# Stacks of layer 1 in one tensor by five copies a head, and another placing of projections and norms

## The edit

The two tensors `stationary` and `moving`, filled by four copies each a head of 128 KB, become one tensor `stacks`, of the same size together, filled by five copies a head: three that carry 256 KB each and two of 128 KB. Beside that the tables place some tasks elsewhere: the projections and the turn of chunk 1 six places earlier, the turns of layer 0's input four and five places earlier, two projections of layer 0 five and one places earlier, layer 0's norm four to five places earlier, the addition of bo eight places later, two masks one and two places later. The splitting of layer 0's weights at the start is placed earlier too.

```diff
@@ -37,8 +37,8 @@
     ("q0", 1, 1, 1), ("k0", 1, 1, 3), ("v0", 1, 0, 6), ("out_proj", 0, 1, 7), ("v0", 1, 1, 8), ("finish", -2, 1, 9),
     ("h1_turn", 0, 0, 10), ("h1_turn", 0, 1, 12), ("mv", 0, 0, 14), ("mv", 0, 1, 15), ("mv", 0, 2, 16), ("mv", 0, 3, 18),
     ("q1", 0, 0, 19), ("k1", 0, 0, 20), ("n_turn", 0, 0, 25), ("finish", -1, 0, 30),
-    ("q1", 0, 1, 37), ("k1", 0, 1, 38), ("n_turn", 0, 1, 39), ("h0_turn", 2, 0, 40), ("h0_turn", 2, 1, 42),
-    ("out_proj", 1, 0, 43), ("q0", 2, 0, 45), ("k0", 2, 0, 46),
+    ("q1", 0, 1, 31), ("k1", 0, 1, 32), ("n_turn", 0, 1, 33), ("h0_turn", 2, 0, 36), ("h0_turn", 2, 1, 37),
+    ("q0", 2, 0, 40), ("out_proj", 1, 0, 43), ("k0", 2, 0, 45),
 )
@@ -48,18 +48,18 @@
     ("ln1_stats", 0, 1, 7), ("ln1_apply", 0, 1, 7),
     ("m_square", 0, 0, 14), ("m_square", 0, 1, 15), ("m_sums", 0, 0, 16), ("m_norms", 0, 0, 16), ("n_scale", 0, 0, 17),
     ("m_square", 0, 2, 17), ("m_square", 0, 3, 19), ("m_sums", 0, 1, 19), ("m_norms", 0, 1, 19), ("n_scale", 0, 1, 20),
-    ("add_bo", 1, 0, 33),
+    ("add_bo", 1, 0, 41),
     ("factors", -1, 0, 27),
-    ("ln0_stats", 2, 0, 30), ("ln0_apply", 2, 0, 30), ("ln0_stats", 2, 1, 32), ("ln0_apply", 2, 1, 32),
+    ("ln0_stats", 2, 0, 25), ("ln0_apply", 2, 0, 25), ("ln0_stats", 2, 1, 28), ("ln0_apply", 2, 1, 28),
     ("mask0", 2, 0, 27), ("mask1", 0, 0, 31), ("mask0", 2, 1, 34), ("mask1", 0, 1, 36),
-    ("mask0", 2, 2, 41), ("mask1", 0, 2, 44),
+    ("mask0", 2, 2, 42), ("mask1", 0, 2, 46),
     ("ln1_stats", 1, 0, 44), ("ln1_apply", 1, 0, 44),
 )
 FOLD_GCN, FOLD_GCN_B, FOLD_Q, FOLD_K, FOLD_QK_B = range(5)
 SPLITS = 4
-SPLITS_AT = ((0, 42), (1, 42), (2, 43))
+SPLITS_AT = ((0, 30), (1, 31), (2, 32))
 FOLD_AT = (("fold", FOLD_GCN, 24), ("fold_bias", FOLD_GCN_B, 26), ("fold", FOLD_Q, 28), ("fold", FOLD_K, 32),
            ("fold_bias", FOLD_QK_B, 36))
 SPLIT_MAP_AT = 22
@@ -174,7 +174,7 @@
     C0, C1 = float(D0) ** -0.5, float(D1) ** -0.5
     DMA = 16
     RAW_DMAS = 5 + 1 + 4 + HC1 + 2
-    STACK_DMAS = 2 * 4
+    STACK_DMAS = 5
     assert (QT, DC, D0, D1, tokens) == (4, 2, 64, 32, BANK)
     plan = Plan(graphs)
@@ -200,8 +200,8 @@
-        stationary = sb("stationary", [P, DC, HC1, 2, tokens], F32R)
-        moving = sb("moving", [P, DC, HC1, 2, tokens], F32R)
+        stacks = sb("stacks", [P, DC, HC1, 4, tokens], F32R)
+        STACK_Q, STACK_NS, STACK_NM, STACK_K = range(4)
         parts = sb("parts", [P, 2, 3, tokens])
@@ -310,10 +310,15 @@
                 if g >= 1:
                     sp.wait_ge(cos_ready, plan.of["Y", g - 1, 4 * c + 3, HC1 - 1].nth + 1)
                 for j in range(HC1):
-                    for dst, first, rows in ((stationary, 0, (0, 0, 1, 1)), (moving, 1, (0, 1, 0, 1))):
-                        for r, which in enumerate(rows):
-                            sp.dma_start(dst[r:P:4, c, j, :, :].bitcast(F32),
-                                         parts[j:P:HC1, which, first:first + 2, :]).then_inc(stacked[c][j], DMA)
+                    for r, (stat, mov) in enumerate(((0, 0), (0, 1), (1, 1))):
+
+                        src = parts[j:P:HC1, stat, 0:2, :]
+                        row, kind = src.ap[0][0], 3 * tokens
+                        src = bass.AP(src.tensor, src.offset, [[row, D1], [(mov - stat) * kind + tokens, 2], [1, 2 * tokens]])
+                        sp.dma_start(stacks[r:P:4, c, j, :, :].bitcast(F32).rearrange("p (s w) n -> p s (w n)", s=2),
+                                     src).then_inc(stacked[c][j], DMA)
+                    sp.dma_start(stacks[3:P:4, c, j, 0:2, :].bitcast(F32), parts[j:P:HC1, 1, 0:2, :]).then_inc(stacked[c][j], DMA)
+                    sp.dma_start(stacks[3:P:4, c, j, 2:4, :].bitcast(F32), parts[j:P:HC1, 0, 1:3, :]).then_inc(stacked[c][j], DMA)
             def load_tok(g):
                 if g >= 1:
@@ -417,13 +422,13 @@
                 else:
                     if u.tile == 0:
                         pe.wait_ge(stacked[u.chunk][u.j], DMA * STACK_DMAS * (u.graph + 1))
-                    nc.tensor.matmul(banks[0][:, :], stationary[:, u.chunk, u.j, 0, q], moving[:, u.chunk, u.j, 1, :],
+                    nc.tensor.matmul(banks[0][:, :], stacks[:, u.chunk, u.j, STACK_Q, q], stacks[:, u.chunk, u.j, STACK_K, :],
                                      start=True, stop=True).then_inc(scores_ready, 1)
             def cosines(u):
                 dst = take_ring(plan.cos_ring[u.nth])
-                nc.tensor.matmul(dst[:, :], stationary[:, u.chunk, u.j, 1, u.tile * P:(u.tile + 1) * P],
-                                 moving[:, u.chunk, u.j, 0, :], start=True, stop=True).then_inc(cos_ready, 1)
+                nc.tensor.matmul(dst[:, :], stacks[:, u.chunk, u.j, STACK_NS, u.tile * P:(u.tile + 1) * P],
+                                 stacks[:, u.chunk, u.j, STACK_NM, :], start=True, stop=True).then_inc(cos_ready, 1)
             def turn_weights(u):
                 if u.kind == "X":
```

## The program it belongs to

```python
h = jnp.maximum(_layernorm(x), 0.0)
x = x + layer0(h, adj)      # 4 heads of 64: softmax(where(adj, q k^T / 8, -max)) @ v @ Wo + bo
h = jnp.maximum(_layernorm(x), 0.0)
x = x + layer1(h, adj)      # 8 heads of 32:
# m = h @ map_w.T + map_b;  n = m / |m| by head;  cos_adj = (n n^T > 0.1)
# q, k = m @ q_w.T + q_b, m @ k_w.T + k_b
# p = softmax(where(adj, -1e10, q k^T / sqrt(32))) * keep
# a = cos_adj * p;  out = relu((a @ (h @ gcn_map_w.T + b)) @ gcn_W.T / (a.sum(-1) + 1))
```

## Where the time went without the edit

| | |
|---|---|
| time, median of 3 | 1730.55 us |
| the profiled execution, its time and its span | 1718.7 us, 1716.9 us |
| TensorE (PE) busy | 1525.9 us, 89% of the span |
| ScalarE (ACT) busy | 1181.5 us, 69% |
| VectorE (DVE) busy | 1069.7 us, 62% |
| GpSimd (POOL) busy | 989.9 us, 58% |
| DMA packets' share of 16 engines' span | 27.9%, 173.04 MB |
| copies into the stacks | 2 x 512 of 128 KB each, 2.1 us from issue to landing |
| chain that ended last | PE 58%, POOL 13%, issue 9%, SyncE's queue 8%, ACT 6%, DVE 4% |

### Its profile

One profiled execution on the slowest core, in us unless ns is written; L12 is line 12 of the kernel. 1 busy time (PEld: TensorE's weight loads), 2 busy tenths in 40 slices (PEclk: granted clock), 3 DMA queues, 4 the chain that ended last, 5 costly groups with the idle time before them and its releaser, 6 DMA issues.

```text
span 1716.9 us, 40136 instructions
## 1 busy us (share of the span) xinstructions
PE 1525.9 (89%) x13612; PEld 1192.6 (69%) x13612; DVE 1069.7 (62%) x3383; ACT 1181.5 (69%) x2776; POOL 989.9 (58%) x1278
## 2 busy tenths in 40 slices
PE   4776989899998989999898999989899998988877
PEld 3554768677776767777686777767677776866655
DVE  1322566756667675666767566676756667676667
ACT  2443677777777777777777777777777777776666
POOL 5676566575656657565665756566575656653410
PEclk9897999999999999999999999999999999999989
DMA  4003222223233222323322232322323232222231
GB/s 123 2 25 135 87 112 111 94 87 105 99 136 112 108 94 86 110 100 136 112 107 95 88 108 99 137 111 101 99 88 109 99 136 112 105 83 106 91 128 57
DMA packets 95096, 173.04 MB, mean 101 GB/s; under 512 B 18608, under 2 KB 62128, under 8 KB 94896
## 3 DMA queue, kind: packets, MB, share of 16 engines
q1 hardware_dynamic: 94896, 170.49, 27.3%
HBM read 27.81 MB, written 8.39 MB: 21 GB/s over the span
## 4 chain that ended last, share of the span: by engine, by line
PE 58%; POOL 13%; issue 9%; SPq 8%; ACT 6%; DVE 4%; DMA 1%; POOLq 0%; DVEq 0%; ACTq 0%
PE work L399 15%; PE turn L379 13%; SPq L315 8%; PE work L457 6%; PE work L451 5%; PE score L420 5%; PE score L413 5%; PE score L425 4%; PE work L535 3%; ACT prob L697 3%; POOL parts L811 2%; PE work L379 2%; ACT prob_t L706 2%; POOL parts L809 2%; DVE prob L590 2%
## 5 line engine op out<-in xcount | busy, mean ns | idle before, releaser
L578 DVE CUSTOM_DVE_ANT_0 prob<-score,mask_sb 128x512 f32<-128x512 f32 x768 | 523.3, 684 | 306.8 <-PE score L420 223.3
L697 ACT ACTIVATE prob<-prob,row_min 128x512 f32<-128x512 f32 x768 | 558.8, 728 | 170.8 <-DVE row_min L578 170.5
L706 ACT COPY prob_t<-turn 128x512 f32<-128x512 f32 x768 | 445.8, 581 | 235.2 <-PE turn L379 232.7
L379 PE MATMUL turn<-ident,prob 128*128 128x128 f32 x3072 | 475.4, 278 | 42.0 <-POOL prob L856 35.4
L379 PEld LDWEIGHTS turn<-ident,prob 128*128 128x128 f32 x3072 | 369.9, 141 | 169.5 <-POOL prob L856 50.0
L590 DVE SCALAR_TENSOR_TENSOR prob<-score,prob 128x512 f32<-128x512 f32 x512 | 350.7, 688 | 153.8 <-PE score L425 136.7
L856 POOL TENSOR_SCALAR prob<-prob,inv 128x512 f32<-128x512 f32 x256 | 176.1, 692 | 192.9 <-DVE inv L586 185.3
L420 PE MATMUL score<-moving,stationary 128*128 128x512 f32 x512 | 227.8, 446 | 20.6 <-DVE row_min L578 16.7
L425 PE MATMUL score<-moving,stationary 128*128 128x512 f32 x512 | 230.3, 454 | 0.0
L451 PE MATMUL work<-prob_t,v_sb 128*64 128x128 f32 x2048 | 143.8, 282 | 42.0 <-ACT prob_t L706 35.5
L413 PE MATMUL score<-k_parts,q_parts 64*128 64x512 f32 x1024 | 155.8, 422 | 17.4 <-DVE prob L590 15.1
(11 more groups left out here) (94 smaller groups left out, 2223.6 us busy)
## 6 DMA issues: line engine op xcount, KB each, us to landing
stationary<-parts SPq DMA_DIRECT2D x512, 128.0 KB, 2.1
moving<-parts SPq DMA_DIRECT2D x512, 128.0 KB, 2.1
tok<-x_dram SPq DMA_DIRECT2D x16, 512.0 KB, 3.7
adj_raw<-adj_dram SPq DMA_DIRECT2D x32, 256.0 KB, 4.5
x_kept<-x_dram SPq DMA_DIRECT2D x16, 512.0 KB, 4.0
out_dram<-x_kept SPq DMA_DIRECT2D x16, 512.0 KB, 3.2
tok_v<-wq_dram SPq DMA_DIRECT2D x1, 256.0 KB, 4.5
tok_v<-wk_dram SPq DMA_DIRECT2D x1, 256.0 KB, 4.7
```

The costliest lines, as they stand in the source:

```text
L379: return nc.tensor.transpose(dst, src, ident[:, :])
L578: nc.vector.tensor_tensor_reduce(out=prob[:, r, :], in0=score_bank[plan.score_ring[u.n] % SCORE_BANKS][:, :], in1=(mask0, mask1)[layer][:, ...
L697: nc.scalar.activation(prob[:, r, :], prob[:, r, :], ACT.Exp, bias=row_min[:, r:r + 1], scale=-1.0, accum_out=total).then_inc(exped, 1)
L706: nc.scalar.copy(prob_t[:, u.n % TURN_RING].rearrange("p c q -> p (c q)"), turn_bank[u.n % 2][:, :]).then_inc(turn_copied, 1)
```

## Timing with the edit

The kernel now needs 3.5% more time.

The changed kernel takes 1790.95 us (median of 4 runs, 1789.9 to 1792.17) against 1729.68 us for the kernel before in the same session: a ratio of 1.0354, 95% interval 1.0335 to 1.0373. It is slower by about 61 us. In the profiled execution the span is 1789.4 us (1716.9 before) and the mean granted clock of TensorE 0.959 (0.980). TensorE carries out the same 13612 matmuls and its busy time still rises from 1525.9 to 1548.1 us.

A forecast was written before the change was run, and what follows sets the result against it. It took TensorE, nearly full in a body of about 100 us but stalled by other engines, as the bound. A 1 us gain less up to 0.7 us, net 0.3 us times sixteen, gave 5 us gained: 1726 us, range 1698 to 1754.

The forecast's parts named there:

- a small gain of 0.3 us a body: Per body: up to 0.7 us lost on the stacks' chain against an estimated 1 us gained; times sixteen, 5 us gained.
- The stacks would land at 847.6: Layer 1's stacks, SyncE's queue: 20 issues of 0.68 us from 832.1 plus 1.9 us landing, 7.9 us sooner.
- The way to the other side that I named: Doubled copies land or issue more slowly, stacks 2 us late, holding up normalising, ScalarE and TensorE: about 1758 us.
- GpSimd would wait longer for the stacks and normalise layer 0's rows at 853.4: Stacks' user comes about 12 us earlier; GpSimd waits, does three splittings (5.8 us), then normalises at 853.4, against 848.68 before.
- TensorE's turn of these rows, at place 37, would slip by 4.7 us: TensorE's turns matching GpSimd's normalising of layer 0's rows slip by 4.7 us.
- about 4 us of projections and turns: Two projections of 1.39 us and turns beside them, done in TensorE's stretch with gaps, missing from the full one behind.
- 0.7 us lost on this chain: Stacks, GpSimd's splitting and normalising, TensorE's turns: net loss of up to 0.7 us a body.
- Bo's addition and layer 0's norm would be worth about 1 us a body: Both leave GpSimd's crowded stretch; with lighter filling behind it, an estimated gain of 1 us a body.
- the path of my forecast: GpSimd waits for the stacks, splits three times, normalises layer 0's rows late; TensorE's matching turns slip by 4.7 us.

## Looking back

### Why the prediction was wrong

I forecast 1726 us, a small gain of 0.3 us a body; the kernel takes 1790.95 us. Where a time in one body of the changed kernel is set against the body before, 34.15 us are taken off, the distance of the two bodies in their traces.

- *The stacks would land at 847.6, 7.9 us sooner than before.* Right: 847.59 by the count of the body before, after 20 issues of 0.69 us each (0.67 before) and a landing of 1.6 us (1.9). The way to the other side that I named began with larger copies that land or issue more slowly. They did not: the median from issue to landing is 2.5 us for 256 KB and was 2.1 us for 128 KB. The Trainium skill's page "DMA: Bandwidth & Descriptors" counts, under "Anatomy of one DMA — SWDGE (gpsimd) path", a fixed part of a transfer's time that does not grow with its size beside a part that does. That path is another than SyncE's, but these numbers agree: twice the bytes added 0.4 us to 2.1 us. What I had made follow from late stacks, ScalarE and TensorE held up by the earlier splitting, came with the stacks on time.
- *GpSimd would wait longer for the stacks and normalise layer 0's rows at 853.4.* Right: it waited 8.31 us, not 4.05, and normalised at 853.92 (888.07 less 34.15).
- *TensorE's turn of these rows, at place 37, would slip by 4.7 us with the normalising, but about 4 us of projections and turns would have been done already and be missing behind it: 0.7 us lost on this chain.* This is the step that failed, in its path and in both of its terms. The turn slipped by 7.7 us (891.30, that is 857.15, against 849.42), and 5.8 us of that were still there at the projection of the output at place 43. It was not the normalising that held it: this ended at 888.76, and TensorE came to the turn only at 891.30 and did not wait for it there. TensorE had stopped sooner, for 4.75 us in front of a product with the values, because the two stage buffers passed GpSimd's wait on to ScalarE, whose copies the product needs; so the product came 5.1 us late. TensorE came out of the stop at half its clock and took 4.36 us to the turn of place 36 where it had taken 2.37, a price of 2.0 us that I had not looked for. Up to the turn of place 37 another 0.6 us came on, with a turn of layer 0's input that had been moved up to place 36. Of the 4 us to be gained behind it only 1.9 came back by place 43: TensorE took 11.57 us from the turn of place 37 to the projection of the output, and 13.51 before. Chunk 1's projections were missing there, as I had said, but I had left out that one of layer 0's, `q0`, was moved into the same stretch, to place 40. It took about 1.5 us there and waited 1.08 us for layer 0's splittings, which stood behind chunk 1's. In all a body lost 4.6 us (104.76 us against 100.17) where I had booked 0.3 us gained.
- *Bo's addition and layer 0's norm would be worth about 1 us a body.* Right as far as it was run: with the five copies and the old places of TensorE's tasks, moving them, with two masks, takes the body from 99.72 to 98.82 us. The five copies alone take it from 100.17 to 99.72 us.

The main cause of the slower time is thus the earlier places of TensorE's tasks, and it is shown: with these alone put back and all else left as changed, the kernel took 1685.38 us (0.9775 of before, 0.9751 to 0.9798), without the stops and with a mean clock of 0.991; with them it takes 1.0354 of before. Within them, q, k and n of chunk 1 at places 31 to 33 cost 71 us by themselves (1756.12 us with layer 0's tasks put back), and layer 0's early turns and projection on top of that about 28 us more. The mechanism: chunk 1's parts can't be split before chunk 0's stacks have landed, 17.5 us after the splitting of n began (864.28 to 881.74); GpSimd then has up to five splittings to do in a row, and their users, and everything that stands behind them in the engines' order, come before it is through. Which of the users stops TensorE can change. With the changed tables it was ScalarE, held by the stage buffers; with a third buffer it was the normalising of layer 0's rows, the path of my forecast (a stop of 4.40 us, 1762.27 us in all); with chunk 1's tasks three places later it was `q0` (a stop of 4.50 us, 1786.62 us). With eight copies, when the stacks landed 7 us later, the stop was 11.69 us and the time 1903.34 us in one run.

What stays open: how the 5.9 us a body between the early and the old places (104.76 and 98.82) divide between the stop, the lower clock and the wait before `q0`. No run took the clock alone away. Open too is what layer 0's early tasks cost by themselves, and what TensorE's early places would cost beside the five copies if the norms, the masks and bo's addition stood at their old places: neither was run.

### What to carry to other kernels

When a task is moved up in an in-order pipeline, compare the time at which its input can be there with the time of the new place, and then follow every engine that queues behind it, down to the buffer that is full: a wait of 4 us on an engine with room cost little here (the five copies alone removed it and gained 0.45 us a body), while the same wait doubled, at an earlier place and with two buffers behind it, stopped three engines. Shortening a chain (five copies in place of eight, 22 us gained, most of it at the two ends of the run) and using up the time it gained (TensorE's tasks up to six places earlier, 100 us lost) are two changes, and are to be timed as two. Work that is "done earlier" on the busiest engine is a gain only if that engine keeps running until the place it was taken from.

### What was not expected of the hardware

In these kernels a long stop of TensorE cost more than its length. The clock was 1.00 up to the stop of 4.75 us and 0.52 in the 5.80 us behind it, and 16 matmuls took 1.97 us that had taken 1.10. The lower clock was seen behind the stops of 4.40, 4.50, 5.53 and 11.69 us in four other kernels, while the shorter one of 1.08 us in the changed kernel itself was followed by matmuls at the higher clock (0.47 us for the first product of 512 columns, where the first behind the stop of 4.75 us took 0.80). The Trainium skill's page "TensorE: Matmul & The Clock Gate" says under "Part 1: The HAM clock gate (the "warmup" mystery)" that an idle array falls back to 1.2 GHz and that activity brings back 2.4 GHz, with nothing between the two; the window at 0.52 and the one at 1.00 behind it agree.
